# Query, key and value products in two halves of 432 columns, with a new layout of the PSUM banks

### What is the reference?

```python
xn = _ln(x) * (1 + sc_msa[:, None, :]) + sh_msa[:, None, :]
qkv = xn @ w_qkv + b_qkv
qkv = qkv.reshape(B, N, 3, NH, HD).transpose(2, 0, 3, 1, 4)
q, k, v = (qkv[0], qkv[1], qkv[2])
q = _ln(q, g_q)
k = _ln(k, g_k)
attn = jax.nn.softmax(jnp.einsum('bhqd,bhkd->bhqk', q, k) * HD ** (-0.5), axis=-1)
o = jnp.einsum('bhqk,bhkd->bhqd', attn, v)
o = o.transpose(0, 2, 1, 3).reshape(B, N, H) @ w_proj + b_proj
x = x + g_msa[:, None, :] * o
xn2 = _ln(x) * (1 + sc_mlp[:, None, :]) + sh_mlp[:, None, :]
h = jax.nn.gelu(xn2 @ w1 + b1, approximate=True)
x = x + g_mlp[:, None, :] * (h @ w2 + b2)
```

### What does the change do?

The query, key and value columns of one token tile were computed in three parts of 288 columns (queries, keys, values), each into a bank of its own, in banks 0 to 5. Now there are two halves, each with the columns of eight heads of all three (3 x 144 = 432), in two banks per tile: banks 2 and 3 for the first tile and 0 and 1 for the second. The other users of the banks move: the MLP's down products to 6 and 7, where the projection's results also lie, its hidden tiles to 4 and 5, the transposes of queries and keys to 2 and 3, and the first scores to 0 and 1. `dense` takes its columns as a function of the weights, and the readers of the moved tiles take the new banks; that is left out below. Waits and the order on TensorE are adapted: the transposes of the normalised input come behind the scores of units 2 and 3; three of the four half products stand where parts stood, and one half instead of three parts stands ahead of the first transposes of the attention's output. The down products wait for the gated projection (`s_pg`).

```diff
@@ -60,6 +60,8 @@
 W_QKV, W_PROJ, W_1 = 0, 3 * H, 4 * H
 W_ALL = 4 * H + MLP
 QK = 2 * H
+HH = H // 2
+QKV_BANK = ((2, 3), (0, 1))
 
 
 def dit_block(nc, x, condT, w_mod, b_mod, w_qkv, b_qkv, g_q, g_k, w_proj, b_proj, w1, b1, w2, b2,
@@ -163,17 +165,26 @@
 
 
         psum = ctx.enter_context(nc.psum_tensor("psum", [P, 8, 512], F32))
-        hidden_bank = (2, 5)
+        hidden_bank = (4, 5)
 
         def score_bank(u):
 
-            return 4 if u == 1 else 2 if u % 2 == 0 else 0
-
-        mod_bank = (5, 3)
-
-        def ln_bank(which, n):
-
-            return (4, 5, 3) if which else (6, 7, 4) if isinstance(n, int) and n == 0 else (6, 7, 6)
+            return 4 if u == 1 else 2 if u % 2 == 0 and u else 0
+
+        mod_bank = (5, 4)
+
+        def n_is(n, value):
+            return isinstance(n, int) and n == value
+
+        def ln_place(which, n, j, t):
+
+            bank, at = ((0, 0), (1, 0), (0, SEQ))[j] if which else ((6, 0), (7, 0), (3 if n_is(n, 0) else 6, 0))[j]
+            return bank, slice(at + t * P, at + (t + 1) * P)
+
+        def ln_seq(which, n, j):
+
+            bank, cols = ln_place(which, n, j, 0)
+            return bank, slice(cols.start, cols.start + SEQ)
 
 
         s_const = sem("constants_made")
...
@@ -430,19 +440,21 @@
                 pe.wait_ge(s_z[which], n + 1)
                 rows = P if j < 2 else TAIL3
                 for t in range(TILES):
-                    last = nc.tensor.transpose(psum[0:rows, ln_bank(which, n)[j], t * P:(t + 1) * P],
+                    bank, cols = ln_place(which, n, j, t)
+                    last = nc.tensor.transpose(psum[0:rows, bank, cols],
                                                z[:, t, j * P:j * P + rows], ident[:, :])
                 last.then_inc(s_zT[which], 1)
 
-            def qkv(q, t, parts=(2, 0, 1)):
+            def qkv(q, t, halves=(0, 1)):
 
                 pe.wait_ge(s_xs[0], 3 * q + 3)
                 tok = slice(t * P, (t + 1) * P)
-                for c in parts:
-                    last = dense(pe, psum[:, 3 * t + c, 0:H], lambda k: xs_hi[0][:, k, tok],
-                                 lambda k: xs_lo[0][:, k, tok], xs_tail[0][:, tok],
-                                 slice(W_QKV + c * H, W_QKV + (c + 1) * H), False)
-                if parts[-1] == 1:
+                for h in halves:
+                    last = dense(pe, psum[:, QKV_BANK[t][h], 0:3 * HH].rearrange("p (c n) -> p c n", c=3),
+                                 lambda k: xs_hi[0][:, k, tok], lambda k: xs_lo[0][:, k, tok], xs_tail[0][:, tok],
+                                 lambda w: w[:, W_QKV:W_QKV + 3 * H].rearrange("p (c n) -> p c n", c=3)[:, :, h * HH:(h + 1) * HH],
+                                 False)
+                if halves[-1] == 1:
                     last.then_inc(s_qkv, 1)
 
             def stack_transpose(q, n):
...
@@ -467,8 +479,8 @@
                     pe.wait_ge(s_qT, 3 * p + 3)
                 if u == 4:
                     pe.wait_ge(s_qlast, p + 1)
-                if u == 2 or u >= 4:
-                    pe.wait_ge(s_exp, UNITS * p + u - 1)
+                if u >= 3:
+                    pe.wait_ge(s_exp, UNITS * p + (1 if u == 3 else u - 1))
                 two = score_bank(u)
                 for kt in range(TILES):
                     for j in range(2):
...
@@ -518,18 +530,18 @@
                 for f in unit_tiles(i):
                     last = dense(pe, psum[:, hidden_bank[i % 2], (f % 2) * SEQ:(f % 2 + 1) * SEQ],
                                  lambda k: xs_hi[1][:, k, :], lambda k: xs_lo[1][:, k, :], xs_tail[1][:, :],
-                                 slice(W_1 + f * P, W_1 + (f + 1) * P), True)
+                                 lambda w: w[:, W_1 + f * P:W_1 + (f + 1) * P], True)
                 last.then_inc(s_up, 1)
 
             def down(m, i):
                 pe.wait_ge(s_hs, MU * m + i + 1)
                 for t in range(TILES):
                     if i == 0:
-                        nc.tensor.matmul(psum[:, t, 0:H], ones_r[:, :], b2_rows[:, :], start=True, stop=False)
+                        nc.tensor.matmul(psum[:, 6 + t, 0:H], ones_r[:, :], b2_rows[:, :], start=True, stop=False)
                     for f in unit_tiles(i):
                         tok = slice((f % 2) * SEQ + t * P, (f % 2) * SEQ + (t + 1) * P)
                         for n, (a, w) in enumerate(((hid_hi, w2_hi), (hid_hi, w2_lo), (hid_lo, w2_hi))):
-                            last = nc.tensor.matmul(psum[:, t, 0:H], a[:, i % 2, tok], w[:, f, :],
+                            last = nc.tensor.matmul(psum[:, 6 + t, 0:H], a[:, i % 2, tok], w[:, f, :],
                                                     start=False, stop=(f == FT - 1 and n == 2))
                 last.then_inc(s_down, 1)
 
@@ -542,8 +554,7 @@
                 between()
                 if not started:
                     up(m, 1)
-                if banks_read is not None:
-                    pe.wait_ge(*banks_read)
+                pe.wait_ge(*banks_read)
                 for i in range(MU - 1):
                     down(m, i)
                     if i + 2 < MU:
@@ -616,30 +627,32 @@
                     scores(p, 0)
                     scores(p, 1)
                     finish()
-                if more:
-                    pe.wait_ge(s_kT, 4 * p + 4)
-                    pe.wait_ge(s_qlast, p + 1)
-                    ln_transpose(0, p + 1, 0)
-                    ln_transpose(0, p + 1, 1)
+                pe.wait_ge(s_kT, 4 * p + 4)
+                pe.wait_ge(s_qlast, p + 1)
                 for g in range(GROUPS):
                     if g < GROUPS - 1:
                         scores(p, 2 * g + 2)
                         if g == 1 and more:
                             pe.wait_ge(s_xv[0], 3 * p + 4)
                             ln_transpose(0, p + 1, 2)
-                        if g == 0 and older:
-                            pe.wait_ge(s_yg, (p - 1) * TILES)
                         scores(p, 2 * g + 3)
+                        if g == 0:
+                            if older:
+                                pe.wait_ge(s_yg, (p - 1) * TILES)
+                            if more:
+                                ln_transpose(0, p + 1, 0)
+                                ln_transpose(0, p + 1, 1)
                     if more and g == GROUPS - 1:
                         pe.wait_ge(s_xv[0], 3 * p + 6)
                         pe.wait_ge(s_exp, UNITS * p + UNITS - 1)
-                        qkv(p + 1, 0, (2,))
+                        qkv(p + 1, 0, (0,))
                     values(p, g)
                 if more:
 
-                    qkv(p + 1, 0, (0,))
+                    qkv(p + 1, 0, (1,))
                 else:
                     pe.wait_ge(s_xs[1], 3 * p)
+                    pe.wait_ge(s_attn, GROUPS * p + 3)
                     up(p - 1, 0)
                 pe.wait_ge(s_attn, GROUPS * p + GROUPS)
                 for t in range(TILES):
@@ -648,8 +661,7 @@
                                                    attn[:, g, t * P:(t + 1) * P], ident[:, :])
                     last.then_inc(s_oT, 1)
                 if more:
-                    qkv(p + 1, 0, (1,))
-                    qkv(p + 1, 1, (2, 0))
+                    qkv(p + 1, 1, (0,))
                 if not prev:
                     pe.wait_ge(s_wproj, 1)
                 if not more:
@@ -665,28 +677,20 @@
                 def between():
                     project(p, 0)
                     project(p, 1)
+
+                def behind(i):
+
                     if more:
-                        pe.wait_ge(s_v, (p + 1) * TILES + TILES)
-
-                def behind(i):
-
-                    if more:
-                        if i == 0:
-                            pe.wait_ge(s_pg, (p + 1) * TILES)
                         stack_transpose(p + 1, i)
                     if i == 2:
                         if more:
                             pe.wait_ge(s_qkn, (p + 1) * TILES + TILES)
                             pe.wait_ge(s_v, (p + 1) * TILES + TILES)
-                        if prev:
-                            pe.wait_ge(s_gelu, MU * (p - 1) + 4)
                         for j in range(3):
                             ln_transpose(1, p, j)
 
                 if prev:
-                    if more:
-                        pe.wait_ge(s_v, (p + 1) * TILES + 1)
-                    mlp(p - 1, (s_qkn, (p + 1) * TILES + 1) if more else None, between, behind, not more)
+                    mlp(p - 1, (s_pg, (p + 1) * TILES), between, behind, not more)
                 else:
                     for i in range(MU - 1):
                         behind(i)
...
@@ -727,10 +732,12 @@
             def qkv_read(q, t):
                 act.wait_ge(s_qkv, q * TILES + t + 1)
                 act.wait_ge(s_qsum, q * TILES)
-                nc.scalar.activation(squares[:, t, :].rearrange("p (c n) -> p c n", c=2),
```

(37 more changed lines are left out.)

### Where does the old version spend its time?

One profiled execution on the slowest core, in us unless ns is written; L12 is line 12 of the kernel. 1 busy time (PEld: TensorE's weight loads), 2 busy tenths in 40 slices (PEclk: granted clock), 3 DMA queues, 4 the chain that ended last, 5 costly groups with the idle time before them and its releaser, 6 DMA issues.

```text
span 362.6 us, 8201 instructions
## 1 busy us (share of the span) xinstructions
PE 319.7 (88%) x2796; PEld 281.6 (78%) x2796; DVE 275.5 (76%) x776; ACT 201.0 (55%) x326; POOL 71.3 (20%) x156
## 2 busy tenths in 40 slices
PE   0879169937999999999999999999999999879895
PEld 0878056826699969995999599959995999469895
DVE  7696985777789788879887988798879876535522
ACT  1056238335666865686567656774777477733331
POOL 1026010061017001700071007100710071000000
PEclk9999758976999999999999999999999999987999
DMA  6990002001200220012001200120101010100010
GB/s 164 259 343 32 1 3 83 2 0 36 65 3 1 61 74 3 0 59 73 0 0 47 83 0 0 32 98 0 49 0 52 2 49 3 52 2 0 0 51 33
DMA packets 12510, 16.43 MB, mean 45 GB/s; under 512 B 1490, under 2 KB 11190, under 8 KB 12483
## 3 DMA queue, kind: packets, MB, share of 16 engines
q1 hardware_dynamic: 12482, 16.08, 15.2%
HBM read 13.69 MB, written 2.38 MB: 44 GB/s over the span
## 4 chain that ended last, share of the span: by engine, by line
PE 69%; DVE 3%; issue 2%; ACT 1%; DVEq 0%; ACTq 0%
PE psum L249 30%; PE psum L532 16%; PE psum L489 7%; PE psum L476 5%; PE psum L457 4%; PE psum L433 2%; PE psum L647 2%; PE psum L502 2%; DVE arena L1049 1%; PE psum L528 1%; ACT arena L722 0%; DVE xs_lo_mlp L914 0%; ACT arena L763 0%; PE psum L503 0%; DVE arena L1011 0%
## 5 line engine op out<-in xcount | busy, mean ns | idle before, releaser
L763 ACT ACTIVATE arena<-psum 128x1024 f32<-128x1024 f32 x64 | 61.7, 1024 | 9.0 <-PE psum L476 8.2
L778 ACT ACTIVATE arena<-psum 128x512 f32<-128x512 f32 (+1 forms) x40 | 22.1, 553 | 50.3 <-PE psum L249 50.2
L370 POOL TENSOR_TENSOR arena<-arena,gain 128x288 f32<-128x288 f32 x16 | 12.2, 761 | 192.0 <-DVE arena L967 192.0
L1041 DVE TENSOR_TENSOR hid_lo<-arena,hid_hi 128x512 fp32r<-128x512 f32 (+1 forms) x40 | 25.7, 643 | 30.0 <-ACT hid_hi L778 30.0
L457 PE MATMUL psum<-ident_r,qk_stack 128*128 128x128 f32 x256 | 29.8, 264 | 17.9 <-DVE qk_stack L978 12.0
L532 PE MATMUL psum<-w_hi,hid_hi 128*128 128x288 f32 x144 | 44.9, 312 | 0.0
L532 PE MATMUL psum<-w_lo,hid_hi 128*128 128x288 f32 x144 | 42.8, 297 | 0.0
L457 PEld LDWEIGHTS psum<-ident_r,qk_stack 128*128 128x128 f32 x256 | 27.1, 150 | 20.2 <-ACT gate_rows L801 8.4
L532 PE MATMUL psum<-w_hi,hid_lo 128*128 128x288 f32 x144 | 42.7, 297 | 0.0
L489 PE MATMUL psum<-arena,v_ext 128*32 128x256 f32 x512 | 34.5, 387 | 0.3 <-ACT arena L763 0.3
L476 PE MATMUL psum<-qT,kT 55*128 55x256 f32 x256 | 29.4, 330 | 2.7 <-DVE arena L1049 1.4
(11 more groups left out here) (142 smaller groups left out, 793.2 us busy)
## 6 DMA issues: line engine op xcount, KB each, us to landing
x_ln<-in_x SPq DMA_DIRECT2D x8, 288.0 KB, 2.9
arena<-in_x SPq DMA_DIRECT2D x8, 288.0 KB, 3.0
out<-arena SPq DMA_DIRECT2D x8, 288.0 KB, 2.2
arena<-in_w_mod SPq DMA_DIRECT2D x1, 1296.0 KB, 12.5
arena<-in_w SPq DMA_DIRECT2D x1, 1296.0 KB
arena<-in_w SPq DMA_DIRECT2D x1, 1152.0 KB
arena<-gate_scratch SPq DMA_DIRECT2D x8, 144.0 KB, 3.5
gate<-gate_scratch SPq DMA_DIRECT2D x8, 144.0 KB, 3.0
```

The source lines that it names most:

```text
L370: nc.gpsimd.tensor_tensor(q_gained[:, t, :].rearrange("p (h d) -> p h d", d=HD), qk_norm[:, t, 0:H].rearrange("p (h d) -> p h d", d=HD), g ...
L763: nc.scalar.activation(prob[:, u % 4, :].rearrange("p (c n) -> p c n", c=2), psum[:, score_bank(u):score_bank(u) + 2, :], ACT.Exp).then_in ...
L778: last = nc.scalar.activation(dst[:, i % 2, 0:n], psum[:, hidden_bank[i % 2], 0:n], ACT.Gelu_apprx_tanh)
L1041: nc.vector.tensor_tensor(hid_lo[:, i % 2, 0:n], hidden[:, i % 2, 0:n], hid_hi[:, i % 2, 0:n], ALU.subtract).then_inc(s_hs, 1)
```

### What were the times without the change?

| what | before |
|---|---|
| median of three runs | 366.28 us (364.75 to 368.89) |
| span of the profiled execution | 362.6 us |
| TensorE busy | 319.7 us (88%) |
| VectorE busy | 275.5 us (76%) |
| ScalarE busy | 201.0 us (55%) |
| TensorE's share of the chain that ended last | 69% |
| mean granted TensorE clock | 0.951 |

### What did the forecast say?

TensorE was taken to bound the kernel in steady state. Growth of 1.5 us in each of six middle passes (9 us) and about 1 us in the last gave 366.3 + 10 = 376 us, set at 375 for VectorE slack; range 367 to 381.

### Did it help?

Change in run time: +4.8%.

The changed kernel takes 383.31 us (383.11 to 384.55, four runs) where the kernel before takes 365.51 us (364.12 to 368.89): a ratio of 1.048, interval 1.043 to 1.053. It is slower by 17.8 us. The profiled executions differ by 18.9 us: 381.5 us against 362.6.

The account below looks back on a forecast made before the run.

Parts of the forecast that it names:

- both waits: TensorE waiting about 0.7 us for the second normalised tile, and down products waiting another 1.0 us for VectorE's gating.
- The price of a product of 432 columns: On TensorE, each 432-column product should take 0.19 to 0.20 us; 28 take 5.5 us a pass instead of 5.6.
- the hoped-for 0.2 us a pass of savings: On TensorE, fewer products and less restarting behind the transposes would perhaps save 0.2 us per pass.
- The 0.44 ns a column and 6 to 13 ns a product: Cost split of TensorE products, read from 0.133 us for 288 columns and 0.119 us for 256.
- The wait for the second normalised tile: Before the first output transposes, TensorE arrives 2.3 us after the attention transposes began, VectorE's tiles 2.9; about 0.7 us wait.
- The growth of that stretch: From attention transposes to first output transposes, TensorE's stretch grows by about 0.5 us net of the saving.
- The wait for the gate: Down products, in the projection's banks, wait until VectorE has gated both tiles: another 1.0 us a pass.
- the new order at the start of a pass: Reading the gated MLP result behind scores 3 instead of ahead of it should change nothing much.
- the sum's count of passes: Growth of 1.5 us in each of six middle passes, 9 us, and about 1 us in the last.
- The way to the other side: VectorE and ScalarE pull gating and normalising ahead of TensorE; only the saving and idle before scores 3 remain, about 363 us.

### Why the time came out as it did, and where the prediction failed

The main cause is the new wait of the MLP's down products for the gated projection. They had moved to PSUM banks 6 and 7, which hold the projection's results, and so could start only when VectorE had gated both tiles. In a middle pass it is worth 1.1 to 1.2 us of the 2.2 us that the pass grew, so some 7 of the 17.8 us in all. That wait alone, put into the kernel before with nothing else changed, took it from 364.6 to 375.9 us, 3.1%; of the 10.0 us between the profiled executions 2.2 lie in the last pass, where that kernel ran 10.2 us at 1.2 GHz and the changed one 3.4, so the 3.1% overstates its share of the 4.8%. Taking it out of the changed kernel, by giving the down products the first tile's banks again and putting the input transposes back ahead of scores 2, brought 383.3 to 375.1 us, of which 2.2 lie in passes 0 and 1.

The second cause is where the products stand. One part of 288 columns moved from behind the attention transposes to ahead of them, with the old banks, widths and waits, took the kernel from 364.6 to 369.9 us, 0.6 us a middle pass. The distance from those transposes to the output's is then set by VectorE (3.19 us, whether 1.5 or 1.9 us of products stand in it), and what was taken out of it is added elsewhere. With both edits a middle pass took 38.25 us, 1.69 more than the 36.56 before and 0.55 less than the changed kernel's; they add. The last 0.55 us was not isolated; by the distances between TensorE's stages 0.2 of it lie ahead of the first value products, where the gated MLP result is awaited later, and 0.4 between the output transposes, where a half stands in place of a part.

Outside the middle passes, passes 0 and 1 grew by 3.5 and 4.1 us, and there the cause is only in part known (below).

The prediction had the direction and both waits, and fell short in the sum: 375 us with a range up to 381, measured 383.3. Its 10 us of growth were 18.9 between the profiled executions. Passes 0 and 1 make 6.1 us of what was missing, the five passes behind them 3.9, and the last pass took 1.2 back. Point by point:

- The price of a product of 432 columns, said to be 0.19 to 0.20 us, was 0.198. But 28 of these take 5.5 us where 42 of 288 columns took 5.6, and of the hoped-for 0.2 us a pass of savings 0.1 came at most: 288 columns cost 0.46 ns a column and 432 the same. The rows before said so already. The 0.44 ns a column and 6 to 13 ns a product came from rounded prices; 2.80 us for 21 products of 288 columns and 1.66 us for 14 of 256 give 0.46 ns a column and less than 1 ns a product. The Trainium skill, "TensorE: Matmul & The Clock Gate", section "Back-to-back issue gap", gives for an isolated product at full clock its columns divided by 2.4, in ns, and 2.5 ns more. That would be 122.5 and 182.5 ns, where the trace has 133 and 198 ns with a weight load for each product: about 11 and 15 ns more, so what comes on top grew with the width.
- The wait for the second normalised tile, said to be 0.7 us, was 0.77. The growth of that stretch, said to be 0.5 us, was 0.8: from the first value products to the second output transposes 13.36 us became 14.19. It is the wait itself: the half between the two output transposes, 0.4 us longer than the part that stood there, was wholly added, and hardly any saving stood against it.
- The wait for the gate, said to be 1.0 us a pass, was 0.99, and the stretch with it grew by 1.1 us.
- That the new order at the start of a pass "should change nothing much" missed 0.2 us a pass: TensorE now waits for the gated MLP result with the transposes still ahead of it.
- The step that failed most is the sum's count of passes. It gave pass 0 nothing, pass 1 the 1.5 us of any other, and the last pass 1 us. Measured: 3.5, 4.1 and -0.2 us. Passes 0 and 1 alone hold 7.6 us of the 18.9. Pass 0 has no MLP and so no wait for the gate, but it has the wait for the normalised tile, and the full clock came back in it at 60.7 us instead of 57.5. The new order of the input transposes may have a part in that: the same reordering in passes 0 and 1 alone took the kernel before from 364.6 to 370.1 us. But taken back in the changed kernel it gave 1.2 us in the median, not clear of noise, and 2.0 in the profiled executions; and among four kernels whose TensorE does the same up to that moment the clock came back anywhere from 57.5 to 60.1 us. In pass 1 the three kernels with halves have the full clock only 5.5 to 6.5 us behind its first scores, those with parts of 288 within 0.9 us, and the three with halves lose 1.4 to 1.9 us more there than in a middle pass. Why stays open; a 1.2 us wait of those first scores for ScalarE stands just ahead in these three kernels and in no other.
- That the last pass did not grow is luck. The wait for the gate stands in it, 1.0 us as predicted, but TensorE was at 1.2 GHz in it for 3.4 us, where the kernel before was for 6.8. With as much low clock as before it would have taken up to 1.7 us more, an estimate from half the difference, and the total would lie still further from the prediction.
- The middle passes came to 2.2 us each and not 1.5, from the three small misses above: 0.3 in the stretch around the output transposes, 0.2 at the start of the pass, and 0.2 around the down products.
- The way to the other side, in which VectorE and ScalarE would use the first tile's earlier products to get ahead, didn't happen. VectorE's order is fixed, and just ahead of the gating it idled 0.77 us for a GELU result whose chain begins with the last output transposes. From these to the end of the gating it took 6.6 us, and 6.7 in the kernel before.

### What carries over to other kernels?

A new layout of PSUM banks is a new set of waits. Before counting what wider products save, list for each bank the last reader ahead of each new writer and look up when it ends: here a gating that ended 1.0 us behind the products' old start cost 1.2 of the 2.2 us that a middle pass grew. Where a chain through other engines has a fixed length (3.19 us here), count the work that stands inside it on the bounding engine; moving work out of it turns that length into idle. And price the first passes by themselves: they have waits and a clock that the steady pass doesn't show.

### What did the runs show of the hardware?

A product of 432 fp32r columns takes 0.198 us from start to start at full clock and one of 288 takes 0.133, the same per column, though the wider one needs a third fewer weight loads.

The clock's return to its full level is not the same in every execution, and it moves the time by more than many changes do. Four kernels with the same TensorE work up to that moment had it back at 57.5, 58.7, 59.6 and 60.1 us, and the first pass took 34.6, 35.3, 36.5 and 36.8 us; the last two also have one part of the products moved, which cost 0.6 us in a later pass. Behind the last attention the low level lasted 6.8 us in the kernel before, 3.4 us in the changed kernel and 10.2 us in the kernel before with the wait for the gate. With the input transposes moved in passes 0 and 1, four executions of the same kernel had spans of 364.4, 367.0, 369.6 and 369.7 us at mean granted clocks of 0.951, 0.942, 0.929 and 0.929; the kernel before had 362.1 us at 0.958 and 367.1 us at 0.938. The Trainium skill, "TensorE: Matmul & The Clock Gate", section "What's actually happening", says that how long a kernel runs at the low clock at its start varies from run to run, and counts it as less than 1% of a usual span; the variation agrees with these runs. The whole spread is larger, 5.3 us of 364.4 or 1.5%, and it needn't lie at the start alone: in the one of these four executions with a trace the clock also falls to 1.2 GHz between passes 0 and 1 (82.4 to 92.7 us) and again in the last pass.
